# Projection stage of a fused attention + FFN block: another order of V, weight casts and statistics for the first chunks

## The diff under test

In the first two chunks, TensorE makes V of chunk 0 directly behind K of chunk 0, with the transposes of blocks 4 to 7 between the V units, and K of chunk 1 and Q of chunk 0 follow. V's weights are cast by ScalarE, with a semaphore of their own (`s_wv`), and Q's weights by VectorE during K of chunk 1. The statistics of blocks 4 and 5 stand ahead of the rope tables, those of 8 to 13 one or two places earlier, and the loads of blocks 8, 9, 12 and 13 are issued earlier. ScalarE's sine stands ahead of two placements. The work that is done is the same.

```diff
--- before.py
+++ after.py
@@ -323,6 +323,7 @@
     s_xn = sem("s_xn")
     s_xt = sem("s_xt")
     s_v = sem("s_v")
+    s_wv = sem("s_wv")
     s_abs = sem("s_abs")
     s_sum = sem("s_sum")
     s_exp = sem("s_exp")
@@ -436,18 +437,24 @@
             load_wc(wv_h, 4 + j, j)
         for j in range(4):
             store_kq(0, j, False)
+        for n in range(8, 10):
+            e.wait_ge(s_xn, n - 3)
+            load_x(n)
         for j in range(4):
-            e.wait_ge(v_wc, 5 + j)
+            e.wait_ge(s_wv, j + 1)
             load_wc(wq_h, 8 + j, j)
-        for n in range(8, 12):
+        for n in range(10, 12):
             e.wait_ge(s_xn, n - 3)
             load_x(n)
         for j in range(4):
             store_kq(1, j, False)
+        for n in range(12, 14):
+            e.wait_ge(s_xn, n - 3)
+            load_x(n)
+        store_v(0)
         for j in range(4):
             store_kq(0, j, True)
-        store_v(0)
-        for n in range(12, 18):
+        for n in range(14, 18):
             e.wait_ge(s_xn, n - 3)
             load_x(n)
         store_v(1)
@@ -464,7 +471,7 @@
             store_v(c)
             if not is_own(c):
                 load_first(c // 2)
-        e.wait_ge(v_wc, 12)
+        e.wait_ge(v_wc, 8)
 
         def load_hp(hp):
             b = hp % 2
@@ -638,16 +645,19 @@
 
         for n in range(4):
             rstd_x(n)
+        rstd_x(4)
+        rstd_x(5)
         for j in range(4):
             rope_sum(kq_index(0, j, False))
-            rstd_x(4 + j)
+            if j < 2:
+                rstd_x(6 + j)
         for j in range(4):
             rope_sum(kq_index(1, j, False))
+            if j in (1, 2):
+                rstd_x(7 + j)
         for j in range(4):
             rope_sum(kq_index(0, j, True))
-            rstd_x(8 + j)
-        rstd_x(12)
-        rstd_x(13)
+            rstd_x(10 + j)
         for c in range(2, NCH):
             for j in range(4):
                 n = 4 * (c + 1) + j + 2
@@ -796,6 +806,11 @@
                     vp[:, ni * 512:(ni + 1) * 512].rearrange(
                         "p (k t) -> p k t", k=4), AF.Copy).then_inc(s_v, 1)
 
+        def cast_v(m):
+            e.wait_ge(d_wc[m % 4], 16 * (m // 4 + 1))
+            e.activation(wvS[:, (m % 4) * 2048:(m % 4 + 1) * 2048],
+                         stage[m % 4], AF.Copy).then_inc(s_wv, 1)
+
         def abs_sum(m):
             e.wait_ge(d_wa[m % 2], 16 * (m // 2 + 1))
             w = wab[:, (m % 2) * 2048:(m % 2 + 1) * 2048]
@@ -810,23 +825,22 @@
         norm_x(2)
         place_x(1)
         norm_x(3)
+        e.wait_ge(v_red, 1)
+        e.activation(trg[:], red[:, 0:320], AF.Sin).then_inc(s_trg, 1)
         place_x(2)
         place_x(3)
-        e.wait_ge(v_red, 1)
-        e.activation(trg[:], red[:, 0:320], AF.Sin).then_inc(s_trg, 1)
         norm_x(4)
         norm_x(5)
-        place_x(4)
-        norm_x(6)
-        place_x(5)
-        norm_x(7)
-        place_x(6)
-        place_x(7)
+        for m in range(4, 8):
+            cast_v(m)
         for k in range(4):
             drain_v(k)
+            place_x(4 + k)
+            if k < 2:
+                norm_x(6 + k)
         norm_x(8)
         norm_x(9)
-        e.wait_ge(v_wc, 12)
+        e.wait_ge(v_wc, 8)
         load_abs(0)
         load_abs(1)
         for k in range(4, 32):
@@ -988,7 +1002,7 @@
             e.drain().then_inc(v_kq, 1)
 
         def cast(m):
-            dst = (wkS, wvS, wqS)[m // 4]
+            dst = wkS if m < 4 else wqS
             e.wait_ge(d_wc[m % 4], 16 * (m // 4 + 1))
             e.tensor_copy(dst[:, (m % 4) * 2048:(m % 4 + 1) * 2048],
                           stage[m % 4]).then_inc(v_wc, 1)
@@ -1015,26 +1029,27 @@
         stats_x(3)
         for m in range(4):
             cast(m)
+        stats_x(4)
+        stats_x(5)
         e.wait_ge(s_trg, 1)
         for n in range(4):
             table(n)
         for j in range(4):
             rope(0, kq_index(0, j, False))
-            stats_x(4 + j)
+            if j < 2:
+                stats_x(6 + j)
         for n in range(4, 8):
             table(n)
         for j in range(4):
             rope(1, kq_index(1, j, False))
-            cast(4 + j)
-        for m in range(8, 12):
-            cast(m)
+            if j in (1, 2):
+                stats_x(7 + j)
+            cast(8 + j)
         for j in range(4):
             rope(0, kq_index(0, j, True))
-            stats_x(8 + j)
+            stats_x(10 + j)
         for n in range(8, 12):
             table(n)
-        stats_x(12)
-        stats_x(13)
         for c in range(2, NCH):
             for j in range(4):
                 n = 4 * (c + 1) + j
@@ -1290,7 +1305,7 @@
         def project_kq(c, j, isq):
             k = kq_index(c, j, isq)
             w = wqS if isq else wkS
-            e.wait_ge(v_wc, (9 if isq else 1) + j)
+            e.wait_ge(v_wc, (5 if isq else 1) + j)
             if k >= 2:
                 e.wait_ge(v_kq, k - 1)
             for half in range(2):
@@ -1306,7 +1321,7 @@
         def project_v(c, r):
             k = 4 * c + r
             for ni in range(2):
-                e.wait_ge(v_wc, 6 + 2 * ni)
+                e.wait_ge(s_wv, 2 + 2 * ni)
                 if k >= 1:
                     e.wait_ge(s_v, 2 * k + ni - 1)
                 for kk in range(8):
@@ -1332,13 +1347,13 @@
         e.wait_ge(s_xt, 4)
         for j in range(4):
             project_kq(0, j, False)
-        for n in range(4, 8):
-            turn_x(n)
+        for j in range(4):
+            project_v(0, j)
+            turn_x(4 + j)
         e.wait_ge(s_xt, 8)
         for j in range(4):
             project_kq(1, j, False)
         for j in range(4):
-            project_v(0, j)
             project_kq(0, j, True)
         for j in range(4):
             project_v(1, j)
```

## The computation

```python
def reference(x, wqkv, wo, w_gate, w_up, w_down):   # x: (4, 4096, 1024) f32
    x = x + layernorm(attention(layernorm(x), wqkv, wo))
    x = x + layernorm(ffn(layernorm(x), w_gate, w_up, w_down))
    return x

def attention(x, wqkv, wo):      # 16 heads of 64
    q, k, v = split(x @ wqkv)
    q, k = rope(q), rope(k)      # rotation by position
    p = softmax(q @ k.T / sqrt(64) + causal)
    return (p @ v) @ wo

def ffn(x, wg, wu, wd):          # activations quantized to int8 steps, weights to -1, 0, 1
    return bit(silu(bit(x, wg)) * bit(x, wu), wd)
```

## Baseline

| | us |
|---|---|
| median of three runs | 2109.1 |
| lowest to highest | 2103.92 to 2110.22 |
| the profiled execution's own time | 2100.06 |
| its span (slowest core, core 6) | 2098.5 |
| PE busy | 1855.4 (88%) |
| DVE busy | 1405.8 (67%) |
| ACT busy | 998.8 (48%) |
| POOL busy | 839.9 (40%) |

### Profiler output for the unedited kernel

How to read it: one execution, slowest core, us unless ns; L and a number is a source line. 1 busy time by engine, 2 the same in 40 slices (tenths; PEclk the granted TensorE clock), 3 DMA queues, 4 the chain that set the end, 5 groups by cost and what they waited for, 6 DMA issues and landing times.

```text
span 2098.5 us, 43480 instructions; the slowest of 8 cores (2081.9 to 2098.5 us)
## 1 busy us (share of the span) xinstructions
PE 1855.4 (88%) x15364; PEld 1000.3 (48%) x15364; DVE 1405.8 (67%) x1991; ACT 998.8 (48%) x1156; POOL 839.9 (40%) x614
## 2 busy tenths in 40 slices
PE   4889998788998999988899966799999999999997
PEld 2334443355555666655566644244444444444443
DVE  6657774787787888877788874455566655555553
ACT  3155564376776787777777755122222222212221
POOL 4435543674575777787767584000000000000000
PEclk9899999699999999999999988799999999999999
DMA  8489887544444252525252521232222222222111
GB/s 265 156 251 283 268 228 206 147 124 150 125 133 141 70 155 69 156 78 146 76 148 79 121 72 39 60 61 51 51 59 57 55 61 51 62 60 51 36 36 50
DMA packets 186522, 235.38 MB, mean 112 GB/s; under 512 B 127294, under 2 KB 149438, under 8 KB 177982
## 3 DMA queue, kind: packets, MB, share of 16 engines
q1 hardware_dynamic: 162236, 129.83, 22.7%
q10 hardware_dynamic: 13824, 67.12, 10.3%
q0 software_dynamic: 10256, 35.66, 6.4%
HBM read 175.70 MB, written 33.78 MB: 100 GB/s over the span
## 4 chain that ended last, share of the span: by engine, by line
PE 57%; DVE 12%; DVEq 9%; DMA 7%; issue 7%; ACT 4%; ACTq 2%; POOLq 1%; POOL 1%; SPq 1%
PE lp L1535 12%; PE dp L1549 11%; PE kqp L1301 6%; PE mp L1389 6%; DVE pm L1085 6%; PE ob L1476 4%; PE vp L1315 4%; PE st L1430 4%; PE st L1441 3%; PE ob L1485 3%; PE cp L1520 3%; ACT pT L888 2%; DVEq L1180 2%; DMA wsg<-wdt 2%; DVEq L1154 1%
## 5 line engine op out<-in xcount | busy, mean ns | idle before, releaser
L888 ACT ACTIVATE pT<-st 128x1024 bf16<-128x1024 f32 x512 | 504.7, 1022 | 216.8 <-PE st L1441 163.6
L1085 DVE TENSOR_REDUCE pm<-mp 128x2 f32<-128x1024 f32 (+2 forms) x384 | 438.4, 1142 | 101.0 <-PE mp L1389 62.2
L1389 PE MATMUL mp<-kS,qS 64*128 64x512 bf16 (+3 forms) x1280 | 307.4, 359 | 75.8 <-DVE pm L1085 62.8
L916 ACT ACTIVATE sgb<-lp,sgu 128x512 f32<-128x512 f32 x128 | 87.9, 687 | 477.6 <-PE lp L1535 474.8
L1090 DVE TENSOR_REDUCE pm<-mp 128x1 f32<-128x512 f32 (+1 forms) x384 | 261.8, 682 | 74.0 <-PE mp L1389 36.3
L1430 PE MATMUL st<-fold,steps_s 64*128 64x512 bf16 (+1 forms) x1152 | 247.1, 372 | 45.7 <-ACT pT L888 28.4
L1535 PE MATMUL lp<-wgS,xqT 128*128 128x512 fp8e4 x1024 | 244.7, 382 | 36.7 <-DVE hbuf L1221 30.1
L735 POOL TENSOR_SCALAR rs<-mv 128x1 f32<-128x1 f32 x32 | 6.9, 217 | 641.8 <-DVE mv L1155 641.8
L1221 DVE SCALAR_TENSOR_TENSOR hbuf<-lp,sgu,sgb 128x512 f32<-128x512 f32 x128 | 95.7, 749 | 249.8 <-PE lp L1535 249.5
L1441 PE MATMUL st<-qS,kS 64*128 64x256 bf16 (+1 forms) x2304 | 246.1, 267 | 0.3 <-issue 0.3
L1535 PE MATMUL lp<-wuS,xqT 128*128 128x512 fp8e4 x1024 | 243.8, 381 | 0.0
(11 more groups left out here) (141 smaller groups left out, 2599.4 us busy)
## 6 DMA issues: line engine op xcount, KB each, us to landing
wsg<-wdt ACTq DMA_DIRECT2D x64, 512.0 KB, 4.0
xin<-x SPq DMA_DIRECT2D x32, 512.0 KB, 9.2
wab<-wgt ACTq DMA_DIRECT2D x16, 1024.0 KB, 8.7
wab<-wut ACTq DMA_DIRECT2D x16, 1024.0 KB, 7.3
wst<-wgt POOLq DMA_DIRECT2D x32, 512.0 KB, 4.5
wst<-wut POOLq DMA_DIRECT2D x32, 512.0 KB, 4.5
kt<-ro SPq DMA_DIRECT2D x32, 256.0 KB, 6.1
vt<-vst SPq DMA_DIRECT2D x8, 1024.0 KB, 7.2
```

Source lines behind the costliest of these rows:

```text
L888: e.activation(pT[:, pb:pb + 1024], st[:, pa:pa + 1024], AF.Exp, scale=0.125).then_inc(s_exp, 1)
L1085: e.reduce_max(bass.AP(pm, po, [[64, 128], [8, 2]]), bass.AP(mp, 0, [[1536, 128], [512, 2], [1, wid]]), axis=AX).then_inc(v_mx, 1)
L1389: i = e.matmul(mp[:, o:o + w], qS[b][lo:hi, s * 128:(s + 1) * 128], kS[b][lo:hi, ko:ko + w], start=(hf == 0 or half == 1), stop=(not tail) ...
```

## A guess before measuring

TensorE's stretch from K(0)'s last unit to K(2)'s first was taken as 91.6 us with about 63 of work, some 29 lost; 29 - 3.5 - 7 - 3 gives about 15, less 2 for FFN loads: 2096 us, range 2086 to 2106.

## On the chip

The edit hardly moved the run time (-0.49%).

| | before | after |
|---|---|---|
| median, us | 2110.81 | 2102.74 |
| ratio after to before, 95% interval | | 0.9951 (0.9936 to 0.9966) |
| the profiled execution's own time | 2100.06 | 2092.96 |
| its span (slowest core) | 2098.5 (core 6) | 2091.4 (core 4) |

The change makes the kernel 0.49% faster, about 10.3 us of 2110 (7.2 to 13.5 by the interval). Some executions ran with one die at a lower clock; they stand in the medians, and the ratio leaves them out.

A forecast was written before the change was run, and what follows sets the result against it.

The forecast's parts named there:

- a term for the FFN weights: After K(2): FFN weight loads start earlier and collide with the token loads, taking 2 us off the gain.
- The gain arises before K(2) and lasts to the end: From K(2) on the order is as before, so nearly all of about 15 us should last to the end.
- 15 us earlier at K(2): At K(2)'s start: 29 us of losses less 3.5, 7 and 3 leaves about 15 us.
- that takes off nearly all of the losses: Between K(0) and K(2): the new order and early loads remove nearly all of some 29 us that TensorE loses.
- 3 us left for all changes between phases: Between K(0) and K(2): about 3 us more go at the changes between phases.
- V(0) in the gap of the transposes as the source of the gain: V units fill the stretch where blocks 4 to 7 are normalized; transposes, 9.1 us of waits before, no longer stop TensorE.
- VectorE as the new limit of K(1) and Q(0), 7 us: In K(1) and Q(0): VectorE's ropes, casts and statistics make about 34 us against TensorE's 27.6, a loss of 7.
- K(0) pushed back by 3.5 us: At K(0)'s last unit: two statistics (3.2 us) ahead of the tables delay the ropes, about 3.5 us later.
- The clock: In K(1): the excess of 16.65 us over 13.8, about 2.8 us, counted among the losses.
- The strongest way to the other side: Late blocks 12 and 13 stretch VectorE in Q(0), and a lower granted clock behind gives the rest back: about 2112 us.

## Review

### Why the prediction was right in sign and size, and where it was wrong

The main cause of the 10 us is that two things no longer come late to TensorE. (K(1) is K of chunk 1, and so on; the starts are means over the cores.) V's weights are cast by ScalarE, which had idle time there, instead of by VectorE between the ropes of K(1); and the blocks of tokens 12 and 13 are loaded ahead of the stores of Q and V. With the casts alone the kernel started K(2) 4.0 us earlier, with the loads alone 3.6; with the whole change 10.1 (132.8 to 122.7 us). The two show at different instants: with the casts alone V(1) starts 3.0 us earlier, and with the loads alone V(1) does not move and only K(2)'s wait for its last placed block shrinks, from 8.1 us to 4.5. Taken out of the whole change, the loads cost 6.0 us (K(2) at 128.7), and V's new place 2.7 (125.4, the mean of six cores); V's place and the casts together cost 10.8 (133.5, 0.7 later than before the change), so the casts are worth about 8.1 there. The parts don't add up, for two reasons that the traces show. With the loads alone, ScalarE issued the first FFN weights at 102.2 us (core 6), behind the drains of V(0), where the whole change issues them at 90.8, and a sum ahead of the last placement waited 1.3 us for them. And the statistics that were moved in among the ropes of K(1) make VectorE later. With V's casts on ScalarE that costs nothing that can be seen (V(1) at 102.0 us with statistics, loads and casts changed, 102.6 with the casts alone); with the casts on VectorE V(1) started at 109.6, 4.0 later than before the change.

The forecast was 2096 us, 13 below the 2109.1 of before; measured were 2102.74 against 2110.81, and 10.3 us by the ratio. It foresaw 15 us at K(2) and 13 at the end; 10.1 came at both. So the forecast had 4.9 us too much at K(2), and took 2 of them back by a term for the FFN weights of which nothing showed. That the total missed by less than its parts is luck. Point by point:

- **The gain arises before K(2) and lasts to the end: right.** The prediction took 2 us off for FFN weights that collide with token loads; nothing of it showed. From K(2) to the end of the projections the kernel takes 230.4 us before and after, and the final ratio, 0.9951, is worth 10.3 us.
- **15 us earlier at K(2): 10.1.** The step that failed is "that takes off nearly all of the losses", with 3 us left for all changes between phases. Left were 1.5 us ahead of K(1), 3.0 in V(1) and 3.1 ahead of K(2), 7.6 together (core 4). The 3.0 and half of the 3.1 come from sums of |w| for the FFN, 2.1 us each, which ScalarE makes between the V units of chunk 1, ahead of their drains and of block 11's placement. The change doesn't touch them. With those sums moved behind chunk 1, both waits in V(1) vanished, K(2)'s fell to 1.52 us, and K(2) started at 117.0, 15.8 us earlier than before the change and 5.7 earlier than after it, of which 5.0 belong to the sums. None of it was left when the projections ended. Reading what the program of ScalarE has between two drains, instead of only how long TensorE waited, would have shown it.
- **V(0) in the gap of the transposes as the source of the gain: wrong in weight.** With V(0) put back behind K(1), and all else changed, K(2) was only 2.7 us later in the mean of six cores, and on two of them hardly or not at all (122.7 and 123.3). In that order the transposes wait 3.5 us, not 9.1, since the earlier statistics have blocks 4 and 5 ready when K(0) ends, and Q(0) alternates with V(0), so that its ropes are never waited for. The new order saves those 3.5 us and runs K(1) at the full clock, and then waits 5.5 us for ropes in Q(0). The gap was not filled at a profit: one wait was traded for another.
- **VectorE as the new limit of K(1) and Q(0), 7 us: right in kind.** From K(1)'s start at 65.53 to V(1)'s at 99.39 are 33.9 us for 27.6 us of work, a loss of 6.3, of which 5.5 are waits for ropes.
- **K(0) pushed back by 3.5 us: 6.0.** It ends at 49.1 us against 43.1 (means over the cores), so this term was too small by 2.5. The first rope, behind the two statistics, starts 4.8 us later (37.6 against 32.8). TensorE waits 3.9 to 6.0 us for it by core, and the two units behind that wait take 9.2 us in the mean instead of the 6.9 of two units at 2.4 GHz; the granted clock was 0.84 from 40 to 49 us on core 4 and 0.69 on core 6. Against this, the stretch from K(0)'s end to K(2) before the change was 1.5 us longer in the mean (89.7 us) than on core 6 (88.2), from which the prediction read.
- **The clock.** In the kernel before, the granted clock was 0.62 from 48 to 66 us, 1.2 GHz for a good part of it, behind and among transposes that TensorE waited for (10.3 of 18 us busy, core 6), and K(1) took 16.65 us. After the change it was 1.00, 2.4 GHz, in that stretch, with 16.4 of 18 us busy (core 4), and K(1) took 13.97. The prediction had this term, 2.8 us, and it came in at 2.7 (2.4 in the mean of the cores). With V(0) put back behind K(1), the clock was 0.81 in that stretch and K(1) took 17.4 us, 0.7 of it a wait (core 1). The Trainium skill's page "TensorE: Matmul & The Clock Gate" (section "Part 1: The HAM clock gate") describes such a clock, full when the engine is kept busy and halved when it is not; the trace agrees in kind with its 0.62 and 1.00.
- **The strongest way to the other side** (VectorE stretched by late blocks 12 and 13 in the middle of Q(0)): it did not happen. Block 12 was waited for by 1.58 us on VectorE (core 4) with Q(0)'s matmuls all done, and TensorE was in V(1), which doesn't need VectorE.

### What to carry to other kernels

When TensorE waits for an engine that has a single stream, look at what stands in that stream ahead of the releaser, and at what that in turn waits for: K(2) waited for the load of a block that it did not need, only because that block's normalization stood ahead of a placement that it did need (with the loads put back, 6.0 us). Move work off an engine before adding work between its items: with earlier statistics between the ropes V(1) started 4.0 us late while VectorE also cast V's weights, and 3.6 early with ScalarE casting them. And a wait that is removed in one phase is a gain only if the work moved out has room behind it: four sums moved out of V(1) brought K(2) 5.7 us forward (117.0 against 122.7), and all of it was given back before the projections ended (353.6 against 353.2).

### What the runs showed of the hardware

A cast on VectorE and GpSimd's work on SBUF lengthened each other; a cast on ScalarE did not. After the change, GpSimd's add beside the cast of Q's first piece at 71.86 us takes 2.30 us, the next ones, beside a rope (74.18) and a statistic (75.75), 1.27 and 1.26, and one beside V's cast on ScalarE (45.63 to 47.54 us) 1.27 (timeline of GpSimd, core 4):

```profile
45.42 1.27 POOL L641 TENSOR_TENSOR ro<-rt 128x512 bf16<-128x512 f32 x1
...
71.91 2.30 POOL L639 TENSOR_TENSOR ro<-rt 128x512 bf16<-128x512 f32 x1 [18.07 <-DVEq L1002]
74.18 1.27 POOL L641 TENSOR_TENSOR ro<-rt 128x512 bf16<-128x512 f32 x1
75.75 1.26 POOL L639 TENSOR_TENSOR ro<-rt 128x512 bf16<-128x512 f32 x1 [0.30 <-DVEq L1002]
```

The 2.30 us are 1.27 and another 1.03, most of the cast's 1.23. The other way round, the cast of Q's second piece starts at 77.35 us while an add runs until 78.24, and takes 1.97 us (timeline of VectorE, core 4):

```profile
77.35 1.97 DVE L1007 CAST wqS<-wab 128x2048 bf16<-128x2048 f32 x1 [0.17 <-issue]
```

The Trainium skill's page "SBUF — State Buffer", section "Who interferes with whom", says that VectorE and GpSimd share a pair of ports under an exclusive lock, that casts can take it, and that ScalarE has ports of its own; the trace agrees, with 2.30 beside 1.27. A cast itself takes 1.23 us on VectorE and 1.91 on ScalarE, so the move made each cast longer, and K(2) still started 4.0 us earlier with this move alone.

The granted clock also differs between cores that do the same work: in the profile with V(0) put back two cores of a die had 0.81 from 66 us to 122, with units of 4.20 us, while the other six had 0.97 to 1.00 in the same stretch and, from 77 us on, units of 3.45. What decides this was not tested.
